# A two-layer graph network: three found tiles in two groups of three, in place of every second

### Which function is being tuned?

```python
edge_index = jnp.stack([src, dst])
h = jnp.maximum(_layernorm(x, axis=-1), 0.0)
x = x + _L0_gnn_ref(h, edge_index, edge_weight1, edge_attr_3, edge_attr_5, L0_gnn_W)
h = jnp.maximum(_layernorm(x, axis=-1), 0.0)
x = x + _L1_gnn_ref(h, L1_gnn_weight, L1_gnn_w_comp, L1_gnn_self_loop_weight, ..., src, dst, edge_type_86)

# layer 1, cut
x = h[src]
msg = jnp.einsum('eb,ebo->eo', w_comp[etype], jnp.einsum('ei,bio->ebo', x, weight))
x_hat = x @ A1_w.T + A1_b
y_hat = h[dst] @ A2_w.T + A2_b + rel_emb[etype]
a = jnp.tanh(jax.nn.relu(jnp.sum(x_hat * y_hat, axis=-1) / scale))
nei = jax.ops.segment_sum(a[:, None] * msg, dst, num_segments=N)
```

### What does the change do?

In layer 1, from group 8 on, the groups whose number leaves 1 when divided by three find two tiles, and the other two of each three find three. The first eight groups still find two, and the last full group still three. Found tiles of layer 1 go from 322 to 342, and gathers down by the same 20. Layer 0, the buffers and the order of the work within a step are as they were.

```diff
-NP = [[2 if s < 8 else 3 for s in range(FULL)], [2 if s < 8 else 3 if s == FULL - 1 else 3 - s % 2 for s in range(FULL)]]
+NP = [[2 if s < 8 else 3 for s in range(FULL)], [2 if s < 8 or s % 3 == 1 else 3 for s in range(FULL)]]
```

### What did one profiled run look like?

How to read it: one execution, slowest core, us unless ns; L and a number is a source line. 1 busy time by engine, 2 the same in 40 slices (tenths; PEclk the granted TensorE clock), 3 DMA queues, 4 the chain that set the end, 5 groups by cost and what they waited for, 6 DMA issues and landing times.

```text
span 3129.5 us, 106733 instructions
## 1 busy us (share of the span) xinstructions
PE 2984.6 (95%) x41254; PEld 2602.7 (83%) x41254; DVE 2611.0 (83%) x3861; ACT 1076.7 (34%) x2563; POOL 2303.4 (74%) x2429
## 2 busy tenths in 40 slices
PE   3999999999999999999799999999999999999997
PEld 3888888888888888888688888888788888888886
DVE  8777777777777777777689999999899999999886
ACT  2111111111111111111445555455555545545453
POOL 6777777777777777777477777777777777777773
PEclk9999999999999999999799999999999999999998
DMA  4111111111111111111233333333333333333332
GB/s 127 29 28 29 29 29 29 29 29 29 28 28 28 29 29 29 29 29 29 74 62 63 60 59 62 59 59 61 57 62 59 58 60 58 62 58 59 62 56 45
DMA packets 216089, 148.48 MB, mean 47 GB/s; under 512 B 121015, under 2 KB 197222, under 8 KB 215528
## 3 DMA queue, kind: packets, MB, share of 16 engines
q1 hardware_dynamic: 137992, 100.77, 13.2%
q0 software_dynamic: 77568, 40.64, 12.9%
HBM read 134.57 MB, written 8.22 MB: 46 GB/s over the span
## 4 chain that ended last, share of the span: by engine, by line
POOL 35%; issue 12%; PE 3%; DVE 1%; ACT 0%; DMA 0%; POOLq 0%; DVEq 0%; ACTq 0%
POOL xg L561 35%; PE ps L635 1%; PE ps L598 1%; PE ps L716 0%; PE ps L648 0%; PE ps L698 0%; PE ps L674 0%; DVE room L1088 0%; DMA xg<-h_table,idx 0%; DVE room L1003 0%; DVE p_left L999 0%; DVE row_var L962 0%; DVE blocks L1017 0%; DVE squares L989 0%; PE ps L618 0%
## 5 line engine op out<-in xcount | busy, mean ns | idle before, releaser
L561 POOL DMA_INDIRECT xg<-h_table,idx x2422 | 2291.4, 946 | 787.5 <-issue 734.8
L635 PE MATMUL ps<-h,blocks 128*128 128x448 f32 x9856 | 2161.0, 372 | 69.9 <-DVE blocks L1017 64.4
L635 PEld LDWEIGHTS ps<-h,blocks 128*128 128x128 f32 x9856 | 1812.5, 188 | 279.1 <-DVE blocks L1017 68.4
L1017 DVE TENSOR_TENSOR blocks<-scratch,ps 128x896 fp32r<-128x896 int16 x704 | 759.8, 1079 | 12.1 <-issue 7.6
L1088 DVE TENSOR_TENSOR room<-coef,ps 128x702 f32<-128x702 f32 (+1 forms) x522 | 606.6, 1204 | 4.9 <-PE ps L716 0.2
L1026 DVE SCALAR_TENSOR_TENSOR scratch<-ramp_sb,scratch,ps 128x448 f32<-128x448 f32 x704 | 475.7, 676 | 148.9 <-PE ps L635 145.8
L879 ACT ACTIVATE p_left<-ps 96x468 f32<-96x468 f32 (+2 forms) x262 | 160.1, 611 | 946.0 <-PE ps L716 938.7
L1031 DVE TENSOR_REDUCE xg<-scratch 128x32 f32<-128x448 f32 x704 | 436.5, 620 | 25.6
L716 PE MATMUL ps<-room,xg 128*32 128x39 f32 (+2 forms) x21882 | 407.6, 209 | 13.5 <-issue 9.0
L716 PEld LDWEIGHTS ps<-room,xg 128*32 128x32 f32 x21882 | 348.5, 109 | 83.3 <-issue 75.1
L892 ACT ACTIVATE p_left<-ps 78x128 f32<-78x128 f32 (+2 forms) x262 | 64.5, 246 | 608.7 <-PE ps L686 329.0
(11 more groups left out here) (108 smaller groups left out, 1025.6 us busy)
## 6 DMA issues: line engine op xcount, KB each, us to landing
xg<-h_table,idx POOLq DMA_INDIRECT x2422
rows_b<-typ_short SPq DMA_DIRECT2D x130, 258.0 KB
scratch<-q_short SPq DMA_DIRECT2D x260, 96.0 KB
rows_b<-dst_short SPq DMA_DIRECT2D x130, 126.0 KB
coef<-in_edge_dram SPq DMA_DIRECT2D x130, 54.0 KB
att_tab<-p_table SPq DMA_DIRECT2D x393, 8.1 KB
p_table<-room SPq DMA_DIRECT2D x8, 297.0 KB, 3.8
X<-in_x_dram SPq DMA_DIRECT2D x7, 224.0 KB, 4.4
```

The costliest lines, as they stand in the source:

```text
L561: pool.indirect_dma_start(xg[:, g.q, t - g.s * J, :], None, h_table[n], bass.IndirectOffsetOnAxis(ap=idx[:, t:t + 1], axis=0)).then_inc(L. ...
L635: last = pe.matmul(found_ps[b], blocks[:, b, c, :], h_2[:, a, c], start=(c == 0 and a == 0), stop=(c == NCH - 1 and a == 1))
L1017: dve.tensor_tensor(blocks[:, b], q_b[:, g.b, i, :].unsqueeze(1).broadcast_to([P, NCH, P]), block_ps.unsqueeze(2).broadcast_to([P, NCH, P] ...
```

### What were the times without the change?

| What | Value |
|---|---|
| Time, median of 3 runs | 3135.86 us (3132.95 to 3136.52) |
| Profiled execution | 3131.31 us |
| Its span | 3129.5 us |
| TensorE busy (matmul) | 2984.6 us, 95% |
| VectorE busy | 2611.0 us, 83% |
| GpSimd busy | 2303.4 us, 74% |
| GpSimd idle between gathers, put down to issue | 734.8 us |
| ScalarE busy | 1076.7 us, 34% |
| Granted TensorE clock, mean | 0.987 |

### Did it help?

| | Before | After |
|---|---|---|
| Median | 3134.82 us (3132.95 to 3136.52, 4 runs) | 3155.83 us (3152.47 to 3159.23, 4 runs) |
| Profiled execution | 3131.31 us | 3159.23 us |

A forecast was written before the change was run, and what follows sets the result against it. The prediction took GpSimd as the bound before and TensorE after; between 10 us more by steps (a lower bound) and 28 us by busy time it took 22 us, giving 3158 us, range 3143 to 3180.

The forecast's parts named there:

- GpSimd sets the pace before: Layer 1's edge loop before the change: GpSimd never waits for another engine; 19 gathers in two steps, 11.86 us a step.
- the 25 us that the prediction gave for 20 gathers: GpSimd's path in layer 1: 20 gathers fewer at 1.248 us each take 25 us off it.
- The bound moves from GpSimd to TensorE: Layer 1's edge loop: 20 more found tiles, 59 us in all, make TensorE the bound, landing 22 us later.
- the 47 us of added work on VectorE: VectorE in layer 1: about 47 us more work, while its waits for gathers should go.
- The lower bound of 10 us by TensorE's steps: TensorE's steps in layer 1: 11.94 us without any wait against 11.86 now, some 10 us over about 120 steps.
- The sum of 28 us by busy time: TensorE in layer 1: 1403 + 59 = 1462 us busy, at layer 0's 98.9% 1478 us against 1450, 28 us more.
- 22 us as the forecast: Whole kernel: 22 us slower, taken with two sums in view, some 10 us by steps and 28 us by busy time.
- the handovers of blocks as they were: Between VectorE and TensorE in layer 1: block handovers stay after the change; no separate size given.

### Why was the prediction right on the time and wrong on the engine?

**The main cause.** The change made the kernel 21 us slower (ratio 1.0067) because the 20 tiles that it moved from GpSimd to be found on chip made VectorE the bound, with TensorE so close behind it that the two held each other up. Three runs of the changed kernel give what each engine needs by itself:

- With both VectorE and TensorE relieved (half of one reduction and one of 14 matmuls left out for each found tile), GpSimd sets the pace: 0.9906 of the kernel before.
- With VectorE alone relieved, its reduction cut from 620 to 386 ns for each found tile, TensorE sets it: 0.9981, 6 us below the kernel before and 27 us below the changed one, although TensorE and GpSimd did all their work.
- With TensorE alone relieved, 13 matmuls in place of 14 for each found tile, VectorE sets it: 1.0021, 7 us above the kernel before. VectorE waited 0.2 us in 1410 for another engine.

So 7 of the 21 us are VectorE's own work. The other 14 us are there only when both engines have all their work, and they show in the trace of the changed kernel: in 1410 us VectorE waited 12.9 us for others, 12.2 of them for TensorE, and TensorE's weight loads waited 34.3 us for blocks of VectorE. Most of VectorE's waits (10.1 us) were for the rows that TensorE places at the end of a step, and not for found tiles or free block buffers (1.1 and 1.0 us). Whether a third buffer for blocks or found tiles would take these waits away was not tried.

The load comes from three instructions of VectorE for each found tile, 1.083 us for the blocks, 0.677 for the pick and 0.620 for the reduction. VectorE's busy time rose by 44 us (2611.0 to 2655.1), and it had only 35 us of waits for others to take them up in 1410 us, of which 12.9 were left after the change. That these sums come near the 28 us between the two spans proves nothing alone, since TensorE's do too (53 us more busy, 25 us less idle); the runs with one engine relieved decide.

**GpSimd sets the pace before: right.** The prediction read this from gathers of 1.248 us back to back. Taking one of the 14 matmuls of each found tile off the kernel before gave 0.9991, 3 us, so TensorE wasn't the bound. With both TensorE and VectorE relieved, the changed kernel ran at 0.9906, so the 25 us that the prediction gave for 20 gathers came off (29 us measured).

**"The bound moves from GpSimd to TensorE": this is the step that failed.** It moved first to VectorE, with TensorE close behind. Taking a matmul off each found tile in the changed kernel, 54 us of TensorE's busy time, brought only 14 us, and the kernel stayed slower than before. The prediction did name the 47 us of added work on VectorE, but put them at nothing in the sum and gave no reason. VectorE's busy share of 91% looked like room. It wasn't: the share leaves out some 87 us of VectorE's gaps in 1410 us that are no waits for others.

**The lower bound of 10 us by TensorE's steps: wrong, and with the wrong sign.** The prediction took 12.87 and 10.07 us for TensorE's work in a step with three and with two tiles, 11.94 us a step in the new rhythm against GpSimd's 11.86. With VectorE relieved, TensorE was busy 99.7% of the time and ran 120 steps in 1410 us, 11.75 us each. The two steps held waits that the matmul rows don't show in full. The weight loads of the same steps in the kernel before do:

```profile
2211.68 2.73 PEld L635 LDWEIGHTS ps<-h,blocks 128*128 128x128 f32 x14 [0.29 <-DVE blocks L1017]
...
2219.80 2.73 PEld L635 LDWEIGHTS ps<-h,blocks 128*128 128x128 f32 x14 [1.58 <-DVE blocks L1017]
```

The wait taken out was 1.20 us where the load waited 1.58, and the step with two tiles held 0.29 us. Without them the steps are 12.49 and 9.78 us, 11.59 on average. Over 1410 us of the kernel before, the weight loads waited 66.7 us for blocks, where the matmul rows leave 46 us of idle time. TensorE alone would have made the change 6 us faster than the kernel before, not 10 us slower.

**The sum of 28 us by busy time, and 22 us as the forecast: the time was right for another reason.** The forecast put all of it on TensorE, with the handovers of blocks as they were. VectorE alone brings 7 us, TensorE alone would have brought 6 us less than before, and 14 us come from the two being nearly level. That this added up to 21 us, one less than forecast, was luck.

**The rhythm of the groups.** With the old number of tiles, but the groups of three in pairs, the kernel stood at 0.9993, so two in a row cost nothing while GpSimd sets the pace. The changed kernel was not run in another order.

**The slope fits, but doesn't decide.** Three tiles in every group, 40 more than the changed kernel, cost 100 us, 2.5 us a tile. That lies between VectorE's 2.38 us and the 2.65 to 3.0 us that TensorE was expected to need. VectorE waited 6.1 us in 1410 for TensorE there, and TensorE's weight loads 39.8 us for VectorE.

On reading the most loaded engine: the Trainium skill (Perfetto Trace Analysis, Identifying the Most-Contended Engine) takes the engine with the highest occupancy as the one to work on, holds occupancy to be, for VectorE and GpSimd, also a fair measure of how near they are to their peak, and warns that the busy share of matmuls is not a good measure of that. The traces bear out the warning: TensorE's matmul share was 98.5% in the changed kernel (1388.87 of 1410 us), and relieving it gave half of what relieving VectorE gave. They don't bear out the choice by the highest occupancy: before the change GpSimd was occupied for 75.6% (1065.91 of 1410 us), less than VectorE's 91.4% (1288.18 us), and it was the bound, since a gap of 0.30 us follows every gather.

### What carries over to other kernels?

When three engines run within a few per cent of each other, price a moved piece of work on every engine that it lands on, and price each engine's room by its waits for others, not by what its busy share leaves: 9% of VectorE looked free here, and 2.5% were. For TensorE read these waits from the weight loads, since the matmul rows hide short ones. To find which engine a change has run into, make one instruction of each suspect shorter in a run of its own and then all together. A single relief, if it is large enough, shows the time that the other engine needs by itself, and the joint one shows what the change would be worth if nothing were in its way. A relief that gives back far less than the work it removes points at a second engine just behind.

### What did the runs show of the hardware?

- VectorE's reduction of 128x448 fp32 values to 128x32 took 620 ns, and of 128x224 took 386 ns: 234 ns for 224 fewer elements in each partition. Carried on in a straight line to no elements, that leaves about 150 ns, an estimate from these two sizes.
- Gathering 128 rows of 32 fp32 values took GpSimd 944 to 946 ns in each of these kernels, with 0.30 us of gap behind it wherever GpSimd didn't wait for a buffer.
- TensorE's busy time for one step isn't a constant of the work: it was 11.82 us in the changed kernel, where its weight loads waited 34.3 us in 1410 for VectorE, and 11.72 us with VectorE relieved, where they waited 3.6 us, for the same matmuls at the same granted clock of 1.00.
